# Cross attention on eight cores: ScalarE's copy of a weight piece, whole or in two halves

## The chip, the cores and the metric

The kernel runs on the 8 cores of one Trainium2 chip. Every core does the same program on its own two of the sixteen batch entries, and no core waits for another. The time is that of the slowest core, in microseconds of the device; lower is better. A core has a matrix engine (TensorE, PE in the profile), VectorE (DVE), ScalarE (ACT), GpSimd (POOL) and a sync engine (SP) that here only issues DMAs. The engines run their own instruction lists in order and meet at semaphores.

## The reference, cut to what matters

```python
def _cross_attention(q_in, kv_in, wq, bq, wk, bk, wv, bv, wo, bo, bias_k, bias_v):
    qh = (q_in @ wq + bq).reshape(b, q_len, H, K)          # H = 16 heads, K = 128
    kh = (kv_in @ wk + bk).reshape(b, t, H, K)
    vh = (kv_in @ wv + bv).reshape(b, t, H, K)
    # one more key and value (bias_k, bias_v) per head is appended
    weights = jax.nn.softmax(jnp.einsum('bqhk,bthk->bhqt', qh, kh) / scale, axis=-1)
    ctx = jnp.einsum('bhqt,bthk->bqhk', weights, vh).reshape(b, q_len, H * K)
    return ctx @ wo + bo

# a self-attention layer first, then
x = x + _cross_attention(_layer_norm(x), ctx, layer 1 weights)
x = x + _cross_attention(_layer_norm(x), ctx, layer 2 weights)
x = x + gelu(_layer_norm(x) @ w_fc1 + b_fc1) @ w_fc2 + b_fc2
```

All is in fp32.

## The kernel before, in words

A product of two fp32 matrices is done in three passes (`three_pass`, L144): each factor is cut into a high part `hi` and the rest `lo`, and hi x lo, lo x hi and hi x hi are summed. All weights come in 51 pieces of 128 x 1024 (the first four are half as wide). A piece goes through four engines. The sync engine loads it into one of four `raw` slots, as soon as the piece four places earlier has been used up by VectorE and GpSimd (`load`, L350). ScalarE copies it to `hi` (`split`, L474, with the copy in L481). VectorE subtracts the first 448 columns, lo = raw - hi (L694), and GpSimd the other 576 (L417); both wait for ScalarE's copy through the semaphore `split_hi_act`. TensorE's projections wait for both (`wait_split`). Pieces named `qo` hold the Q and the output weights of two heads (tiles `long_hi`, `long_lo`), pieces `kv` the K and V weights of two heads, and pieces `mlp` a quarter of the last two products (tiles `short_hi`, `short_lo`).

Each of the two cross layers is a loop over 20 steps, `h` from 0 to 19, with one head entering per step and the stages of a head spread over several steps. In step `h` of a layer the engines do, each in this order:

- TensorE (L1119 on): the transposes of head h-3's weights (`head_turned`, L1039), the scores of head h-1 (L1129), the projections of the step (Q of head h, and in the first and last steps a K or V projection of "fill" work), the output product of head h-5 (`head_output`), the weighted values of head h-3 (`head_values`, L1048).
- ScalarE (L621 on): `av_hi`, the high part of the weighted values of head h-4 (L626, waits for L1048 of the step before); the two exponentials of head h-1 (L632, wait for VectorE's maximum of this step); the evacuation of Q (L515) and, where there is one, of K (L508); the copy of the piece that `SPLIT_CROSS` lists for step h+1 (L643, L644).
- VectorE (L867 on): the evacuation of the transposes (L875), the maximum of the scores (L878), `av_lo` (L769, waits for `av_hi`), the reciprocal (L777) and the normalisation of head h-2 (L781, two instructions on 128 x 128, one for each batch entry; the transposes of the next step wait for them), its share of the piece of step h (L694), a V evacuation (L719).
- GpSimd (L454 on): its share of the piece of step h (L417), nothing else.

`SPLIT_CROSS` (L53) says which piece belongs to which step. In layer 0 the odd steps 1 to 13 have a `qo` piece each, steps 2, 14, 16, 18 and 19 a `kv` piece and step 15 a `qo` piece; in layer 1 the odd steps 1 to 13 have a `qo` piece, step 2 a `kv` piece and steps 6, 8, 10 and 12 an `mlp` piece. The order on each engine is that of the program; no planner moves anything. In the profile's names, `v_sb` also stands for tiles that share its memory: the scores' exponentials, the transposed weights and Q.

Of the kernel before, what the change touches and what calls it, by code (L numbers as in the profile page):

```python
# [38 lines left out]
PIECE = 1024  # L39
# [21 lines left out]
def in_steps(split, steps):  # L61

    return [piece for step in range(steps) for piece in split.get(step, [])]


STEPS = H + 4
# [4 lines left out]
HELD = ("wo0", "qo")  # L71
SHORT = [x for x in PIECES if x[0] not in HELD]
LONG = [x for x in PIECES if x[0] in HELD]
RAW_SLOTS, SHORT_SLOTS, LONG_SLOTS = 4, 5, 4
WARM_UPS, WARM_NORM, WARM_TRANSPOSED = 9, 9, 5
HI_ACT = 1024
# [3 lines left out]
def columns(piece, count=PIECE):  # L80

    return count // 2 if piece in HALVES else count
# [74 lines left out]
def build(nc, d, out):  # L157
    with ExitStack() as ctx:
# [103 lines left out]
        def param(ly, which, first=0, count=H):  # L262
            at = SMALL["params"][0] + H * (4 * ly + which) + first
            return small[:, at:at + count]

        def raw_of(piece):
            return raw[NUMBER[piece] % RAW_SLOTS]

        def hi_lo(piece):

            if piece[0] in HELD:
                i = LONG.index(piece) % LONG_SLOTS
                return long_hi[i], long_lo[i]
            i = SHORT.index(piece) % SHORT_SLOTS
            return short_hi[i], short_lo[i]
# [44 lines left out]
        def half_of(tile, u):  # L320

            return tile[:, B * P * (u % 2):B * P * (u % 2) + B * P]
# [8 lines left out]
        def weighted(u):  # L331
            return head_bank(u)[:, B * P:2 * B * P]

        def unit(ly, h):

            return H * ly + h if 0 <= h < H else None
# [64 lines left out]
        @block.gpsimd  # L401
        def _(pool):
            pool.memset(eps[:], EPS).then_inc(const, 1)
            pool.memset(mean_w[:], 1.0 / P).then_inc(const, 1)
            pool.memset(ones[:], 1.0).then_inc(const, 1)

            def split(piece):

                if LO_DVE == PIECE:
                    return  # L410
                hi, lo = hi_lo(piece)
                cut = slice(columns(piece, LO_DVE), columns(piece))
                if HI_ACT > LO_DVE:
                    pool.wait_ge(split_hi_act, NUMBER[piece] + 1)
                if HI_ACT < PIECE:
                    pool.wait_ge(split_hi_dve, NUMBER[piece] + 1)
                pool.tensor_tensor(lo[:, cut], raw_of(piece)[:, cut], hi[:, cut].bitcast(F32), ALU.subtract).then_inc(split_lo_pool, 1)  # L417

            def add_bias(n):

                pool.wait_ge(out_bias_in, 16 * B * (n + 1))
                pool.wait_ge(xn_ready, B * (n + 1))

                pool.wait_ge(hT_lo_ready, KT * (n + 1))
                pool.tensor_tensor(flat(X[:]), flat(X[:]), flat(out_bias[:]), ALU.add).then_inc(bias_added, 1)

            def bias_k(ly):

                if ly:
                    pool.wait_ge(s_done, H * ly)  # L430
                for b in range(B):
                    pool.tensor_copy(k_sb[:, :, b, P:P + 1], param(ly, BIAS_K).rearrange("p (h o) -> p h o", o=1)).then_inc(bias_k_ready, 1)

            for piece in SPLIT_AHEAD:
                split(piece)
            for s in range(UNITS):
                p, b = divmod(s, 2)
                for piece in SPLIT_SELF.get(s, []):
                    split(piece)

                pool.wait_ge(rec0_done, 2 * s + 2)

                pool.wait_ge(normA_done, s + 1)
                factor = rsum[1][:, b, :].rearrange("p (i o) -> p i o", o=1).to_broadcast([P, 2, L])
                pool.tensor_tensor(probs[1][b][:], probs[1][b][:], factor, ALU.mult).then_inc(normB_done, 1)  # L445
                if s == SHIFT_STEP - 2:
                    pool.wait_ge(shift_rows_in, 32)
                    pool.tensor_tensor(shift_diff, shift_rows, shift_off, ALU.subtract).then_inc(shift_ready, 1)
                if s == 4:
                    bias_k(0)  # L450
            for piece in SPLIT_BRIDGE:
                split(piece)
            add_bias(0)
            for ly in range(LAYERS):  # L454
                for h in range(STEPS):
                    for piece in SPLIT_CROSS[ly].get(h, []):
                        split(piece)
                if ly == 0:
                    bias_k(1)
                    for piece in SPLIT_BETWEEN:  # L460
                        split(piece)
                add_bias(ly + 1)

        @block.scalar
        def _(act):
# [8 lines left out]
            def split(piece):  # L474

                i = NUMBER[piece]
                act.wait_ge(raw_in[i % RAW_SLOTS], 16 * (i // RAW_SLOTS + 1))
                wait_slot(act, piece)
                hi, _ = hi_lo(piece)
                cut = slice(0, columns(piece, HI_ACT))  # L480
                act.activation(hi[:, cut], raw_of(piece)[:, cut], ACT.Copy).then_inc(split_hi_act, 1)  # L481

            def evac(job):
# [136 lines left out]
            for ly in range(LAYERS):  # L620
                for h in range(STEPS):  # L621
                    if (u := unit(ly, h - 4)) is not None:
                        act.wait_ge(av_done, u + 1)

                        wait(act, o_done, u - 1)
                        act.activation(half_of(av_hi, u), weighted(u), ACT.Identity, bias=param(ly, BIAS_V, h - 4, 1)).then_inc(av_hi_ready, 1)  # L626
                    if (u := unit(ly, h - 1)) is not None:
                        act.wait_ge(max_done, u + 1)

                        wait(act, t_done, u - 2)  # L630
                        for b in range(B):
                            ins = act.activation(cp[u % 3][:, b, :], SB[u % 2][:, 256 * b:256 * b + P + 1], ACT.Exp,  # L632
                                                 bias=c_nmax[:, u % 3, b:b + 1], accum_out=c_sums[:, u % 3, b:b + 1])
                        ins.then_inc(exp_done, 1)
                    jobs = cross_jobs(ly, h)
                    if h < H:
                        evac(jobs[0])
                    if h == 0:
                        load_table(ACT.Exp)
                    for job in jobs[1:] if h < H else []:  # L640
                        evac(job)

                    for piece in SPLIT_CROSS[ly].get(h + 1, []):  # L643
                        split(piece)  # L644
                    for job in jobs if h >= H else []:
                        evac(job)
                    if ly == 0 and h in NEXT_SHIFT:

                        half = NEXT_SHIFT.index(h)
                        act.wait_ge(v_ready, H // 4 * (half + 1))  # L650
                        load_shift(act, 1, half)

                load_table(ACT.Sqrt)
                evac_next = iter(job for job in (BETWEEN if ly == 0 else []) if job[0] == "K")
                norm_std(ly + 1)
                if ly == 0:
                    evac(next(evac_next))
                    split(SPLIT_BETWEEN[0])
                scale_offset(ly + 1)
                if ly == 0:  # L660
                    evac(next(evac_next))
                    split(SPLIT_BETWEEN[1])
                for job in evac_next:
                    evac(job)
                if ly == LAYERS - 1:
                    load_table(ACT.Gelu)
# [14 lines left out]
        def _(dve):  # L681
            def split(piece):

                i, (hi, lo) = NUMBER[piece], hi_lo(piece)
                if HI_ACT < PIECE:
                    dve.wait_ge(raw_in[i % RAW_SLOTS], 16 * (i // RAW_SLOTS + 1))
                    wait_slot(dve, piece)
                    cut = slice(columns(piece, HI_ACT), columns(piece))
                    dve.tensor_copy(hi[:, cut], raw_of(piece)[:, cut]).then_inc(split_hi_dve, 1)
                    if HI_ACT < LO_DVE:  # L690
                        dve.wait_ge(split_hi_dve, i + 1)
                dve.wait_ge(split_hi_act, i + 1)
                cut = slice(0, columns(piece, LO_DVE))
                dve.tensor_tensor(lo[:, cut], raw_of(piece)[:, cut], hi[:, cut].bitcast(F32), ALU.subtract).then_inc(split_lo_dve, 1)  # L694

# [572 lines left out]
```

## Time and profile before

| | before |
|---|---|
| median of 3 runs | 259.12 us (258.92 to 259.54) |
| profiled execution: time | 259.95 us |
| profiled execution: span of the slowest core | 258.2 us (cores 256.1 to 258.2) |
| busy: TensorE / VectorE / ScalarE / GpSimd | 96% / 73% / 73% / 38% |
| the cross layers in the span | about 127 to 178 us and 190 to 238 us |

The span is the time from the first to the last instruction of a core in the profile; the profiled execution's own time is a little longer. A busy share is an average over stages that have different limits, so the stage in question is read from its own rows: instructions in order of time, and who waited for whom. In the timeline a row gives the start, the length, the engine, the line, and what is written from what; "x2" says that two instructions were merged, and their length is that of both. A bracket at the end is the idle time before the row and what ended it.

### The profile page before, as it was taken

The numbers are of one execution on the slowest core, as the hardware profiler recorded it, in microseconds if no ns is written. First come the engines' busy times: TensorE is split into PE (matmuls) and PEld (weight loads), VectorE is DVE, ScalarE is ACT, GpSimd is POOL, SyncE is SP. The second block draws the span as 40 slices with busy tenths as digits, with TensorE's granted clock in tenths as the row PEclk, the third lists the DMA queues.
The fourth block names the chain that finished last, engine by engine and source line by source line (L and its number), as shares of the span: only waits on it lengthen the run. The fifth ranks groups of instructions, "written<-read, shape, count | busy, mean of one in ns | idle before, by whom it ended". The sixth has DMA issues, their size and how long they took to land.

```text
span 258.2 us, 5740 instructions; the slowest of 8 cores (256.1 to 258.2 us)
## 1 busy us (share of the span) xinstructions
PE 246.9 (96%) x1966; PEld 220.3 (85%) x1966; DVE 187.7 (73%) x449; ACT 188.8 (73%) x493; POOL 97.0 (38%) x82
## 2 busy tenths in 40 slices
PE   6769999999999999999999999999999999999895
PEld 6658977887788878789989999999999999998895
DVE  1456886869577987558766887995957899986631
ACT  5359986879576896665887778976678899965490
POOL 1374564243142635423572222534266255510010
PEclk9979999999999999999999999999999999999999
DMA  6977244732201224162583533345354356700001
GB/s 161 272 204 225 102 140 119 109 89 81 84 17 68 81 86 161 18 230 81 124 260 107 165 110 136 102 167 146 119 165 135 112 178 183 91 3 0 3 1 41
DMA packets 10076, 30.18 MB, mean 117 GB/s; under 512 B 1120, under 2 KB 2880, under 8 KB 10048
## 3 DMA queue, kind: packets, MB, share of 16 engines
q1 hardware_dynamic: 9616, 28.25, 37.4%
q10 hardware_dynamic: 432, 1.57, 2.4%
q8 instruction: 16, 0.26, 0.4%
q14 instruction: 12, 0.10, 0.1%
HBM read 29.54 MB, written 0.28 MB: 115 GB/s over the span
## 4 chain that ended last, share of the span: by engine, by line
PE 69%; DVE 11%; ACT 8%; issue 6%; DMA 3%; SPq 1%; POOL 1%; ACTq 0%
PE bank L146 15%; PE bank L148 12%; PE bank L147 12%; PE bank L1003 6%; PE bank L973 6%; PE bank L988 5%; PE bank L1129 3%; DMA raw<-in_w 3%; PE bank L1048 2%; PE bank L1039 2%; ACT v_sb L632 2%; ACT av_hi L626 2%; DVE av_lo L769 2%; DVE v_sb L781 1%; ACT long_hi L481 1%
## 5 line engine op out<-in xcount | busy, mean ns | idle before, releaser
L417 POOL TENSOR_TENSOR short_lo<-raw,short_hi 128x576 fp32r<-128x576 f32 (+1 forms) x34 | 48.4, 1425 | 59.5 <-ACT short_hi L481 57.3
L417 POOL TENSOR_TENSOR long_lo<-raw,long_hi 128x576 fp32r<-128x576 f32 x17 | 25.6, 1508 | 36.3 <-ACT long_hi L481 36.0
L481 ACT ACTIVATE short_hi<-raw 128x1024 fp32r<-128x1024 f32 (+1 forms) x34 | 34.4, 1011 | 3.9 <-DMA raw<-in_w_halves 2.6
L632 ACT ACTIVATE v_sb<-bank,c_nmax 128x129 f32<-128x129 f32 x64 | 23.0, 366 | 13.5 <-DVE c_nmax L878 13.2
L694 DVE TENSOR_TENSOR short_lo<-raw,short_hi 128x448 fp32r<-128x448 f32 (+1 forms) x34 | 27.8, 817 | 5.0 <-ACT short_hi L481 5.0
L445 POOL TENSOR_TENSOR pB<-pB,rsumB 128x512 f32<-128x512 f32 x16 | 17.0, 1061 | 34.7 <-DVE pA L818 34.7
L805 DVE TENSOR_REDUCE nmaxA<-bank 128x2 f32<-128x512 f32 x16 | 11.0, 688 | 15.3 <-PE bank L973 15.2
L781 DVE TENSOR_SCALAR v_sb<-v_sb,c_rsum 128x128 f32<-128x128 f32 x64 | 21.2, 372 | 1.1
L573 ACT ACTIVATE pA<-bank,nmaxA 128x256 f32<-128x256 f32 x32 | 14.9, 470 | 9.4 <-DVE nmaxA L805 9.2
L146 PE MATMUL bank<-q0h,long_hi 128*128 128x256 f32 x64 | 20.5, 321 | 0.6 <-DVE v_sb L719 0.4
L1129 PE MATMUL bank<-k_sb,v_sb 128*128 128x129 f32 x128 | 19.8, 277 | 0.1
L1048 PE MATMUL bank<-v_sb 128*128 128x128 f32 x128 | 19.5, 274 | 0.0
L146 PE MATMUL bank<-c_lo,short_hi 128*128 128x256 f32 x64 | 19.3, 302 | 0.1
L508 ACT ACTIVATE k_sb<-bank,small 128x256 f32<-128x256 f32 x32 | 13.4, 475 | 7.7 <-PE bank L148 7.6
L146 PE MATMUL bank<-short_lo,c_hi 128*128 128x256 f32 x64 | 18.4, 288 | 0.3 <-ACT k_sb L508 0.3
L146 PE MATMUL bank<-long_lo,av_hi 128*128 128x256 f32 x64 | 18.4, 288 | 0.2 <-DVE av_lo L769 0.2
L626 ACT ACTIVATE av_hi<-bank,small 128x256 fp32r<-128x256 f32 x32 | 15.3, 478 | 4.3 <-PE bank L1048 4.3
L769 DVE SCALAR_TENSOR_TENSOR av_lo<-bank,small,av_hi 128x256 fp32r<-128x256 f32 x32 | 15.3, 479 | 4.0 <-ACT av_hi L626 3.6
L481 ACT ACTIVATE long_hi<-raw 128x1024 fp32r<-128x1024 f32 x17 | 18.0, 1062 | 0.0
L147 PE MATMUL bank<-c_hi,short_lo 128*128 128x256 f32 x64 | 18.0, 281 | 0.0
L147 PE MATMUL bank<-q0h,long_lo 128*128 128x256 f32 x64 | 18.0, 281 | 0.0
L148 PE MATMUL bank<-q0h,long_hi 128*128 128x256 f32 x64 | 18.0, 281 | 0.0
(162 smaller groups left out, 866.2 us busy)
## 6 DMA issues: line engine op xcount, KB each, us to landing
raw<-in_w SPq DMA_DIRECT2D x47, 512.0 KB, 3.5
raw<-in_w_halves SPq DMA_DIRECT2D x4, 256.0 KB, 5.0
v_sb<-shift_dram ACTq DMA_DIRECT2D x2, 512.0 KB, 4.7
u_raw<-in_out_biases SPq DMA_DIRECT2D x6, 128.0 KB, 7.7
shift<-shift_dram SPq DMA_DIRECT2D x1, 512.0 KB, 7.1
shift<-shift_dram ACTq DMA_DIRECT2D x1, 512.0 KB, 5.5
X<-in_x SPq DMA_DIRECT2D x1, 256.0 KB, 3.9
u_raw<-in_u SPq DMA_DIRECT2D x1, 256.0 KB, 4.1
```

What stands on the lines that cost most here:

```text
L146: pe.matmul(out, w_hi, m_lo, start=start, stop=False, skip_group_check=skip)
L147: pe.matmul(out, w_lo, m_hi, start=False, stop=False, skip_group_check=skip)
L148: return pe.matmul(out, w_hi, m_hi, start=False, stop=stop, skip_group_check=skip)
L417: pool.tensor_tensor(lo[:, cut], raw_of(piece)[:, cut], hi[:, cut].bitcast(F32), ALU.subtract).then_inc(split_lo_pool, 1)
L481: act.activation(hi[:, cut], raw_of(piece)[:, cut], ACT.Copy).then_inc(split_hi_act, 1)
L626: act.activation(half_of(av_hi, u), weighted(u), ACT.Identity, bias=param(ly, BIAS_V, h - 4, 1)).then_inc(av_hi_ready, 1)
L632: ins = act.activation(cp[u % 3][:, b, :], SB[u % 2][:, 256 * b:256 * b + P + 1], ACT.Exp, bias=c_nmax[:, u % 3, b:b + 1], accum_out=c_sum ...
L694: dve.tensor_tensor(lo[:, cut], raw_of(piece)[:, cut], hi[:, cut].bitcast(F32), ALU.subtract).then_inc(split_lo_dve, 1)
L769: dve.scalar_tensor_tensor(half_of(av_lo, u), weighted(u), param(ly, BIAS_V, h - 4, 1), half_of(av_hi, u).bitcast(F32), ALU.add, ALU.subtr ...
L781: ins = dve.tensor_scalar(row, row, c_rsum[:, i, b:b + 1], None, ALU.mult)
L1048: ins = pe.matmul(weighted(u)[:, P * b:P * b + P], v_sb[:, b, P * (h - 3):P * (h - 3) + P], cpT[u % 2][:, b, :], start=True, stop=True)
L1129: ins = pe.matmul(SB[u % 2][:, 256 * b:256 * b + P + 1], q_sb[u % 2][:, b, :], k_sb[:, h - 1, b, :], start=True, stop=True)
```

## The change

In the cross layers ScalarE no longer copies a piece with one instruction at the end of step h, but copies its first 512 columns there and its second 512 columns in step h+1, after `av_hi` and before the exponentials. VectorE waits for the first half alone, whose 512 columns hold its 448; GpSimd waits for both. So that one semaphore can count halves, a whole copy elsewhere adds 2 to it and a half adds 1. The number of the copy instructions in the cross layers doubles from 25 to 50; nothing else is added or taken away.

```diff
+HALVED = in_steps(SPLIT_CROSS[0], STEPS) + in_steps(SPLIT_CROSS[1], STEPS)
...
                 if HI_ACT > LO_DVE:
-                    pool.wait_ge(split_hi_act, NUMBER[piece] + 1)
+                    pool.wait_ge(split_hi_act, 2 * NUMBER[piece] + 2)
...
                 cut = slice(0, columns(piece, HI_ACT))
+                act.activation(hi[:, cut], raw_of(piece)[:, cut], ACT.Copy).then_inc(split_hi_act, 2)
+
+            def split_half(piece, half):
+
+                i = NUMBER[piece]
+                if half == 0:
+                    act.wait_ge(raw_in[i % RAW_SLOTS], 16 * (i // RAW_SLOTS + 1))
+                    wait_slot(act, piece)
+                hi, _ = hi_lo(piece)
+                cut = slice(PIECE // 2 * half, PIECE // 2 * (half + 1))
                 act.activation(hi[:, cut], raw_of(piece)[:, cut], ACT.Copy).then_inc(split_hi_act, 1)
...
                         act.activation(half_of(av_hi, u), weighted(u), ACT.Identity, bias=param(ly, BIAS_V, h - 4, 1)).then_inc(av_hi_ready, 1)
+                    for piece in SPLIT_CROSS[ly].get(h, []):
+                        split_half(piece, 1)
                     if (u := unit(ly, h - 1)) is not None:
                         act.wait_ge(max_done, u + 1)
...
                     for piece in SPLIT_CROSS[ly].get(h + 1, []):
-                        split(piece)
+                        split_half(piece, 0)
...
-                dve.wait_ge(split_hi_act, i + 1)
+                dve.wait_ge(split_hi_act, 2 * i + (1 if piece in HALVED else 2))
```

## Rows read from the trace of the kernel before

**Rows 1.** The page: the span, and the busy shares of the engines.

```profile
span 258.2 us, 5740 instructions; the slowest of 8 cores (256.1 to 258.2 us)
...
PE 246.9 (96%) x1966; PEld 220.3 (85%) x1966; DVE 187.7 (73%) x449; ACT 188.8 (73%) x493; POOL 97.0 (38%) x82
```

**Rows 2.** Waits of PEld, 128 to 239 us: us in total, times, longest.

```profile
PEld bank L1039 <- DVE v_sb L781: 2.9, 11, 0.3
```

**Rows 3.** The chain of waits, whole run: start, us, what.

```profile
127.58 0.95 ACT long_hi L481
...
151.17 0.48 DVE av_lo L769
...
151.80 0.48 issue
```

**Rows 4.** Timeline of TensorE, pairs of steps in both layers: start, us, engine, line.

```profile
149.84 0.38 PE L1039 MATMUL bank<-small,v_sb 128*128 128x128 f32 x2
...
152.61 0.44 PE L1039 MATMUL bank<-small,v_sb 128*128 128x128 f32 x2
...
153.25 0.36 PE L146 MATMUL bank<-q0h,long_hi 128*128 128x256 f32 x1
...
168.67 0.44 PE L1039 MATMUL bank<-small,v_sb 128*128 128x128 f32 x2
...
227.21 0.38 PE L1039 MATMUL bank<-small,v_sb 128*128 128x128 f32 x2
```

**Rows 5.** Timeline of VectorE, steps 5 and 9 of layer 0.

```profile
141.32 0.48 DVE L781 TENSOR_SCALAR v_sb<-v_sb,c_rsum 128x128 f32<-128x128 f32 x2
...
150.70 0.43 DVE L878 TENSOR_REDUCE c_nmax<-bank 128x2 f32<-128x258 f32 x1
...
151.76 0.80 DVE L781 TENSOR_SCALAR v_sb<-v_sb,c_rsum 128x128 f32<-128x128 f32 x2
152.47 0.61 DVE L694 TENSOR_TENSOR long_lo<-raw,long_hi 128x448 fp32r<-128x448 f32 x1
```

**Rows 6.** Timeline of GpSimd, pieces of steps 5 and 9 of layer 0.

```profile
139.51 1.43 POOL L417 TENSOR_TENSOR long_lo<-raw,long_hi 128x576 fp32r<-128x576 f32 x1 [4.63 <-ACT long_hi L481]
...
150.84 1.43 POOL L417 TENSOR_TENSOR long_lo<-raw,long_hi 128x576 fp32r<-128x576 f32 x1 [3.92 <-ACT long_hi L481]
```

**Rows 7.** Normalisations in steps 8 and 9: min/median/max ns, first and last start.

```profile
L781 DVE TENSOR_SCALAR v_sb<-v_sb,c_rsum x2: 283/286/289, 149.1 to 149.3; 128x128 f32<-128x128 f32 x2
...
L781 DVE TENSOR_SCALAR v_sb<-v_sb,c_rsum x2: 275/436/598, 151.8 to 152.3; 128x128 f32<-128x128 f32 x2
```

**Rows 8.** Timeline of ScalarE, from step 8 to step 10 of layer 0.

```profile
149.35 0.47 ACT L515 ACTIVATE v_sb<-bank,small 128x256 f32<-128x256 f32 x1
149.70 1.06 ACT L481 ACTIVATE long_hi<-raw 128x1024 fp32r<-128x1024 f32 x1
150.65 0.48 ACT L626 ACTIVATE av_hi<-bank,small 128x256 fp32r<-128x256 f32 x1
151.16 0.37 ACT L632 ACTIVATE v_sb<-bank,c_nmax 128x129 f32<-128x129 f32 x1
...
155.06 1.06 ACT L481 ACTIVATE long_hi<-raw 128x1024 fp32r<-128x1024 f32 x1
```

**Rows 9.** Timeline of ScalarE, start of the run: one of the 512-column copies.

```profile
9.73 0.63 ACT L481 ACTIVATE short_hi<-raw 128x512 fp32r<-128x512 f32 x1 [1.32 <-DMA raw<-in_w_halves]
10.27 0.58 ACT L497 ACTIVATE k0h<-bank 128x512 fp32r<-128x512 f32 x1
```

**Rows 10.** Timeline of ScalarE, step 5 of either layer.

```profile
139.41 0.47 ACT L626 ACTIVATE av_hi<-bank,small 128x256 fp32r<-128x256 f32 x1
...
203.47 0.47 ACT L626 ACTIVATE av_hi<-bank,small 128x256 fp32r<-128x256 f32 x1
```

**Rows 11.** Loads: the page's DMA issues (median us to landing); waits for them.

```profile
raw<-in_w SPq DMA_DIRECT2D x47, 512.0 KB, 3.5
...
ACT short_hi L481 <- DMA raw<-in_w: 1.3, 1, 1.3
```

## The prediction

> **What bounds the kernel now.** I read the busy shares first: TensorE is busy 96% of a 258.2 us span [rows 1]. So nothing is won unless a wait of TensorE goes, and anything that makes it wait longer is paid in full. Next I read the waits of TensorE's weight loads between 128 and 239 us, the two cross layers: the wait that repeats is the transposes (L1039) for VectorE's normalisation (L781), 11 times, 2.9 us [rows 2]. That is the whole stock that a better order could win in the steady steps.
>
> Then the question is why the normalisation is late. The chain of waits goes through ScalarE's copy and `av_hi` to `av_lo` at 151.17, then has 0.48 us of "issue" at 151.80, inside the normalisation [rows 3]. "Issue" means that the profile names no cause, so I looked at all engines from 149 to 156 us, one odd and one even step of layer 0. TensorE's transposes are at 149.84, the next at 152.61 [rows 4]: 2.77 us, of which one wait of 2.9 / 11 = 0.26 us [rows 2], so 2.51 of work. VectorE issues the normalisation at 151.76, but the two instructions take 0.80 us [rows 5]. GpSimd's subtraction of the same weight piece runs from 150.84 to 152.27 [rows 6]. In the step before, where GpSimd is idle, each half of the normalisation takes 283 to 289 ns; here one takes 598 ns [rows 7]. So VectorE stands still until about 0.31 us later, 152.07, which is 1.23 us after GpSimd's start. I read this as one engine blocking the other, and the normalisation ending 1.71 us after GpSimd started (152.55 - 150.84), whatever else is ready.
>
> The Trainium skill, page "SBUF — State Buffer", section "Who interferes with whom", says that VectorE's two-port operations and GpSimd share a port pair and that the one that issues first keeps it for its whole instruction. The trace agrees on the order; the 598 ns show the pair free again 0.2 us before the recorded end of GpSimd's span. By the rule's full block both kernels would shift alike, and the difference below would stay.
>
> So the hidden step of the cycle is GpSimd's start. It follows the end of ScalarE's copy by 0.08 us (149.70 + 1.06 = 150.76, then 150.84) [rows 6, 8]. From GpSimd's start S the cycle is: normalisation done at S + 1.71, VectorE's own subtraction from S + 1.63 [rows 5], the evacuation and the maximum behind it, exponentials, Q, and the next copy at 155.06 = S + 4.22 [rows 8]; then 1.06 + 0.08 to the next S. That makes 5.36 us; the copies are 5.36 apart (155.06 - 149.70). The sum closes without `av_hi` in it: the printed chain is only a near tie.
>
> **The change, part by part.**
>
> *The copy in two.* GpSimd still waits for both halves; VectorE's subtraction (448 columns) waits for the first alone. A 512-column copy of this line takes 0.63 us and the next instruction starts 0.54 us after it (9.73 to 10.27) [rows 9]; the whole takes 1.06, its successor starts after 0.95 [rows 8]. Bounds for a half inside the cross layers: half of the whole (0.475 and 0.53) below, the measured half (0.54 and 0.63) above. I take the upper, as it is the same shape and line.
>
> *The second half behind `av_hi`.* In the steady step the first half starts at 149.70 as the whole did, and `av_hi` can start at 150.24 instead of 150.65 (its values are done some 0.6 us after TensorE's values of the step before, which end ahead of the transposes of 149.84). A 128x256 operation occupies ScalarE 0.35 us (149.35 to 149.70) [rows 8], so the second half runs from 150.59 to 151.22 and GpSimd starts at 151.30 instead of 150.84: +0.46 us (lower bound 0.30). ScalarE is free for the exponentials at 151.13; they wait for the maximum, which ends at 151.13 (150.70 + 0.43) [rows 5], so they lose nothing. Idle time of ScalarE hides the half itself; without that cover it would cost up to 0.54 us more per piece.
>
> *What the earlier `av_hi` buys.* `av_lo` is at 151.17 because the maximum before it on VectorE ends at 151.13 [rows 3, 5]. It gains at most about 0.12 us (VectorE's start-to-start of the maximum is near 0.35), and the normalisation would be asked for at 151.64. GpSimd, started at 151.30, still has the pair. So the gain is zero, and the normalisation moves with GpSimd.
>
> *The new cycle.* From S: 4.22 to the first half, 0.54, 0.35, 0.63, 0.08 = 5.82 us for two steps against 5.35 to 5.36. TensorE's own work for two is 2 x 2.51 = 5.0, so the rest is its wait. The order between normalisation and GpSimd holds: TensorE's transposes follow S by 1.77 (152.61 - 150.84), those of the next step by 2.51 more, and the normalisation is ready 1.80 after these (151.64 - 149.84): S + 6.08, with GpSimd at S + 5.82, 0.26 us ahead.
>
> *Where it starts and ends, layer 0.* The first steady piece is that of step 5. Its `av_hi` waits for TensorE and stays at 139.41 [rows 10]; the second half follows, and GpSimd starts at 139.41 + 0.35 + 0.63 + 0.08 = 140.47 instead of 139.51 [rows 6], so that it still holds VectorE at 141.32, where the normalisation was free before (0.48 us) [rows 5]. Five cycles (steps 7 to 15) later S is 140.47 + 5 x 5.82 = 169.57, TensorE's transposes 169.57 + 1.77 = 171.34 instead of 168.67 [rows 4]: **+2.67**. In the even steps of the last pairs, which also carry pieces, the same cycle runs once more, interleaved, with the same length. Behind step 16 TensorE has the projections of the next layer, and all shifts together.
>
> *Layer 1.* Step 5: `av_hi` stays at 203.47 [rows 10], GpSimd starts at 204.53, which I take to hold the normalisation as in layer 0. Four cycles (steps 7 to 13): 204.53 + 23.28 = 227.81, transposes 229.58 instead of 227.21 [rows 4]: **+2.37**.
>
> *The first steps.* In steps 1 to 3 no `av_hi` stands between the halves. Two halves occupy 1.08 against 0.95 in the chain at 127.58 [rows 3]: **+0.13** once (zero by the lower bound); behind it TensorE has fill work.
>
> *Edits at nothing.* The semaphore counts, doubled, add no instruction. In steps 18 and 19 the second half waits behind `av_hi` for TensorE and GpSimd's part lands up to 2.4 us later, but those pieces feed projections between the layers, which come later still. The sync engine reloads a raw slot when GpSimd is done, so loads move by the same 0.5 us; four slots at 2.7 us or more a piece leave over 10 us, a load lands in 3.5, and ScalarE's only wait on such a load is 1.3 us, at the start [rows 11]. If that cover went, a late load would hold ScalarE.
>
> **Sum.** 2.67 + 2.37 + 0.13 = 5.2 us. On the profiled execution (span 258.2, time 259.95) that is a span of 263.4 and a time of 265.1. That execution lies 0.8 above the median; on the median of 259.12 it is **264.3 us**. With the lower bound of a half the same sum has cycles of 5.66: first starts at 140.37 and 204.43, ends at 170.44 and 228.84 for TensorE, so +1.77 + 1.63, no 0.13, or 262.5.
>
> **Rivals.**
> *Faster.* The 0.48 of issue is no block by GpSimd, and the printed chain is right: copy, `av_hi`, `av_lo`, normalisation. Then `av_hi` comes 0.41 earlier and the 2.9 us of waits go: 256.2 to 256.4. For it: the chain as printed, and the near tie of `av_lo` with `av_hi`. Against: a 283 ns instruction takes 598 only with GpSimd at work [rows 7]. Chance 0.10.
> *The normalisation gets ahead of GpSimd.* The lead is 0.26 us; if it turns into a lag of 0.2, TensorE's 11 waits go, but GpSimd waits for the normalisation (0.49) or also for VectorE's subtraction (0.61), ends 0.8 to 1.4 us later than in the forecast's cycle, and the Q projection waits for its piece: it is at 153.25 [rows 4], 0.98 behind the end of GpSimd's subtraction at 152.27. Then some 0.2 to 0.65 us per pair at nine pairs: 261 to 265. It decides in the same direction. Chance 0.08.
> *No change.* The slip of GpSimd shrinks below TensorE's slack (a half much cheaper than its row, `av_hi` not delaying it): 258.7 to 259.6. Against: both halves and `av_hi` are in series by the program. Chance 0.06.
> *Forecast* 0.76.
>
> **How the numbers follow.** A measurement tells some 0.2%, 0.5 us, from nothing. Faster 0.10, same 0.06, slower 0.84 (forecast and flipped order). Range 261.0 to 265.8: it takes in the lower bound, the flipped order and 1.5 us above for pairs that I took as hidden; it leaves out the fast and the unchanged case.
>
> **What would show it.** Right: in odd steps GpSimd starts 0.08 behind the second half; the first instruction of a normalisation grows from 598 to about 1,200 ns; the waits of L1039 rise from 2.9 to some 8 us; copies 5.8 apart; `av_hi` earlier without gain. Wrong: copies 5.1 apart and no waits of L1039 (faster), or new waits of the projections on GpSimd (flipped order).

## The result, and the profile after

| | before | changed |
|---|---|---|
| median | 259.33 us (258.92 to 260.13, 4 runs) | 263.95 us (263.63 to 263.99, 4 runs) |
| ratio | | 1.0171, 95% interval 1.0145 to 1.0198 |
| profiled execution: span of the slowest core | 258.2 us | 262.1 us |

The change made the kernel slower by 4.6 us. The forecast was 264.3 us. In the changed file the lines are numbered anew: the copy in halves is L492, the whole copy L482, `av_hi` L637, the exponentials L645, GpSimd's subtraction L418, VectorE's L707, the normalisation L794, the transposes L1052.

The page of the changed kernel; busy shares hardly move [rows 1].

```profile
span 262.1 us, 5771 instructions; the slowest of 8 cores (260.1 to 262.1 us)
...
PE 248.4 (95%) x1966; PEld 221.7 (85%) x1966; DVE 193.4 (74%) x449; ACT 191.2 (73%) x518; POOL 96.6 (37%) x82
```

Waits of the weight loads of the changed kernel in the cross layers (us in total, times, longest): they answer to [rows 2], where this wait was 2.9 us, 11 times.

```profile
PEld bank L1052 <- DVE v_sb L794: 8.0, 16, 1.0
```

The chain of waits of the changed kernel, one normalisation. The "issue" inside it was 0.48 us in [rows 3].

```profile
150.91 0.04 DVE v_sb L794
150.95 1.06 issue
152.01 0.28 DVE v_sb L794
152.29 0.04 issue
152.34 0.44 PE bank L1052 x2
```

ScalarE's timeline in the changed kernel, steps 8 to 10 of layer 0; it answers to [rows 8].

```profile
148.99 0.64 ACT L492 ACTIVATE long_hi<-raw 128x512 fp32r<-128x512 f32 x1
149.51 0.48 ACT L637 ACTIVATE av_hi<-bank,small 128x256 fp32r<-128x256 f32 x1
149.86 0.64 ACT L492 ACTIVATE long_hi<-raw 128x512 fp32r<-128x512 f32 x1
150.44 0.37 ACT L645 ACTIVATE v_sb<-bank,c_nmax 128x129 f32<-128x129 f32 x1
...
154.78 0.64 ACT L492 ACTIVATE long_hi<-raw 128x512 fp32r<-128x512 f32 x1
```

GpSimd's timeline, the same steps [rows 6].

```profile
150.58 1.42 POOL L418 TENSOR_TENSOR long_lo<-raw,long_hi 128x576 fp32r<-128x576 f32 x1 [4.38 <-ACT long_hi L492]
156.38 1.42 POOL L418 TENSOR_TENSOR long_lo<-raw,long_hi 128x576 fp32r<-128x576 f32 x1 [4.38 <-ACT long_hi L492]
```

VectorE's timeline, the same steps [rows 5].

```profile
149.98 0.43 DVE L891 TENSOR_REDUCE c_nmax<-bank 128x2 f32<-128x258 f32 x1
150.32 0.48 DVE L782 SCALAR_TENSOR_TENSOR av_lo<-bank,small,av_hi 128x256 fp32r<-128x256 f32 x1
...
150.91 1.37 DVE L794 TENSOR_SCALAR v_sb<-v_sb,c_rsum 128x128 f32<-128x128 f32 x2
152.20 0.61 DVE L707 TENSOR_TENSOR long_lo<-raw,long_hi 128x448 fp32r<-128x448 f32 x1
```

The same two normalisation instructions apart (min/median/max in ns), to be held against [rows 7].

```profile
L794 DVE TENSOR_SCALAR v_sb<-v_sb,c_rsum x2: 274/725/1176, 150.9 to 152.0; 128x128 f32<-128x128 f32 x2
```

`av_hi` starts 0.52 us behind the first half instead of 0.95 behind the whole copy, and `av_lo` no longer waits for it. But GpSimd starts 1.59 us after the copying began (150.58 - 148.99) instead of 1.14 (150.84 - 149.70). VectorE asks for its normalisation 0.33 us after GpSimd's start (150.91) instead of 0.92, and the first instruction takes 1,176 ns instead of 598. The normalisation ends at 152.29, 1.71 us after GpSimd's start, as before. GpSimd's starts are 5.80 us apart.

Where the time came from, by the starts of the scores (L1129 before, L1142 after) on core 6 of both executions:

```
stretch                                  before                       after                        difference
layer 0, step 1 to step 3                126.01 to 132.17 =  6.16     125.59 to 131.43 =  5.84     -0.32
layer 0, step 3 to step 5                132.17 to 138.64 =  6.47     131.43 to 137.94 =  6.51     +0.04
layer 0, step 5, to layer 1, step 1      138.64 to 190.45 = 51.81     137.94 to 192.48 = 54.54     +2.73
layer 1, step 1 to step 5                190.45 to 202.70 = 12.25     192.48 to 204.81 = 12.33     +0.08
layer 1, step 5 to step 14               202.70 to 226.62 = 23.92     204.81 to 231.11 = 26.30     +2.38
```

They sum to 4.9 us. Of the third stretch, 2.78 us have come by the scores of step 16, and nothing is added behind it (-0.05). What lies outside them (-0.4 at the start up to step 1, +0.3 at the end) differs by such amounts between cores of one execution too.

### The profile page after: what moved, and what is told of

The parts are those of the page before. It is cut to its first block, busy times and chain, and to the rows that moved or that the text cites. A ratio compares the mean times of both kernels' runs of the same rounds, so it can differ in the third digit from the quotient of the medians.

```text
span 262.1 us, 5771 instructions; the slowest of 8 cores (260.1 to 262.1 us)
## 1 busy us (share of the span) xinstructions
PE 248.4 (95%) x1966; PEld 221.7 (85%) x1966; DVE 193.4 (74%) x449; ACT 191.2 (73%) x518; POOL 96.6 (37%) x82
## 4 chain that ended last, share of the span: by engine, by line
PE 75%; DVE 10%; issue 5%; ACT 4%; DMA 3%; SPq 1%; POOL 1%; ACTq 0%
PE bank L147 16%; PE bank L149 13%; PE bank L148 13%; PE bank L1016 6%; PE bank L986 6%; PE bank L1001 5%; PE bank L1061 4%; PE bank L1142 4%; PE bank L1052 4%; DMA raw<-in_w 3%; DVE v_sb L794 2%; DVE av_lo L782 1%; DVE v_sb L888 1%; DVE short_lo L707 1%; PE bank L1188 1%
## 5 line engine op out<-in xcount | busy, mean ns | idle before, releaser
L418 POOL TENSOR_TENSOR short_lo<-raw,short_hi 128x576 fp32r<-128x576 f32 (+1 forms) x34 | 48.7, 1435 | 57.2 <-ACT short_hi L482 37.9
L418 POOL TENSOR_TENSOR long_lo<-raw,long_hi 128x576 fp32r<-128x576 f32 x17 | 24.9, 1464 | 42.7 <-ACT long_hi L492 41.4
L645 ACT ACTIVATE v_sb<-bank,c_nmax 128x129 f32<-128x129 f32 x64 | 23.0, 366 | 15.6 <-DVE c_nmax L891 14.9
L707 DVE TENSOR_TENSOR short_lo<-raw,short_hi 128x448 fp32r<-128x448 f32 (+1 forms) x34 | 27.2, 800 | 4.3 <-ACT short_hi L482 4.3
L794 DVE TENSOR_SCALAR v_sb<-v_sb,c_rsum 128x128 f32<-128x128 f32 x64 | 28.4, 485 | 1.1
L482 ACT ACTIVATE short_hi<-raw 128x1024 fp32r<-128x1024 f32 (+1 forms) x24 | 23.7, 989 | 3.0 <-DMA raw<-in_w_halves 2.0
L1142 PE MATMUL bank<-k_sb,v_sb 128*128 128x129 f32 x128 | 19.8, 277 | 0.3 <-ACT v_sb L526 0.2
L637 ACT ACTIVATE av_hi<-bank,small 128x256 fp32r<-128x256 f32 x32 | 15.3, 477 | 5.5 <-PE bank L1061 5.5
L492 ACT ACTIVATE long_hi<-raw 128x512 fp32r<-128x512 f32 x30 | 18.6, 635 | 0.1
L149 PE MATMUL bank<-q0h,long_hi 128*128 128x256 f32 x64 | 18.0, 281 | 0.0
```

The source lines that it names most:

```text
L149: return pe.matmul(out, w_hi, m_hi, start=False, stop=stop, skip_group_check=skip)
L794: ins = dve.tensor_scalar(row, row, c_rsum[:, i, b:b + 1], None, ALU.mult)
L1142: ins = pe.matmul(SB[u % 2][:, 256 * b:256 * b + P + 1], q_sb[u % 2][:, b, :], k_sb[:, h - 1, b, :], start=True, stop=True)
```

## The experiments

The theory is that of the prediction: GpSimd's start sets the cycle, because VectorE's normalisation stands still while GpSimd subtracts. The rivals that the runs were to tell apart from it: the price is that of the added instructions (A), of the place in front of the exponentials (B, D), of ScalarE's changed order as such (C), or it is `av_hi` that counts (E). Ratios are to the kernel before, run on the same chip beside them (median 259.46 us for the first four experiments, 259.76 for the last two). In the code, "..." marks what is left out, and comments are added.

**The cut without the move.**

```diff
                     for piece in SPLIT_CROSS[ly].get(h + 1, []):
                         split_half(piece, 0)
+                        split_half(piece, 1)
...
-                    for piece in SPLIT_CROSS[ly].get(h, []):
-                        split_half(piece, 1)
```

> Both halves of a piece at the end of step h, one directly behind the other: the cut into two without the move. Theory (GpSimd's start sets the cycle, through VectorE's normalisation, which stands still while GpSimd subtracts): GpSimd starts 0.54 + 0.63 - 1.06 = 0.11 us later than in the kernel before, a cycle of two steps is 5.46 to 5.47 us instead of 5.35 (changed kernel: 5.80), six such shifts in layer 0 and five in layer 1 make +1.2, less 0.3 won at step 2 of layer 0 (GpSimd no longer held up by VectorE there): about +0.9 on the kernel before, ratio 1.003 to 1.004. Rival A (the loss is the price of 25 more instructions on ScalarE): nearly all of the loss stays, ratio 1.014 or more. Rival B (the loss comes from the place in front of the exponentials): no loss, ratio 1.000 or below.

Measured: 260.12 us, ratio 1.0023 (1.0005 to 1.0040). GpSimd's timeline of this kernel:

```profile
149.95 1.42 POOL L418 TENSOR_TENSOR long_lo<-raw,long_hi 128x576 fp32r<-128x576 f32 x1 [4.01 <-ACT long_hi L492]
155.38 1.42 POOL L418 TENSOR_TENSOR long_lo<-raw,long_hi 128x576 fp32r<-128x576 f32 x1 [4.01 <-ACT long_hi L492]
```

The cycle is 5.43 us, against 5.46 expected, and the ratio is a little below the expected 1.003 to 1.004, which the interval takes in. With the 25 added instructions the kernel loses 0.6 us net, of the 4.6 (the 0.3 won in the first steps is in it); A falls as the main cause. B's bound (1.000) lies just outside the interval, so this run alone speaks against it only weakly; the swapped version below decides on it.

**The move without the cut.**

```diff
                     for piece in SPLIT_CROSS[ly].get(h, []):
-                        split_half(piece, 1)
+                        split(piece)
...
-                    for piece in SPLIT_CROSS[ly].get(h + 1, []):
-                        split_half(piece, 0)
...
-                dve.wait_ge(split_hi_act, 2 * i + (1 if piece in HALVED else 2))
+                dve.wait_ge(split_hi_act, 2 * i + 2)
```

VectorE thus waits for the whole copy again, as in the kernel before.

> The piece is copied whole, by one instruction of 1024 columns, in step h+1 behind av_hi and before the exponentials: the move without the cut. Theory: av_hi can start when TensorE's values are done, about 4.54 us after GpSimd's start, the copy 0.35 later, and GpSimd 1.06 + 0.08 behind that: a cycle of about 6.03 us, 0.23 longer than in the changed kernel, ratio to the kernel before 1.025 to 1.030 (about 266 us). Rival A (the price is in the added instructions): fewer instructions than the changed kernel, so no slower than it, ratio 1.017 or below.

Measured: 267.32 us, ratio 1.0292 (1.0260 to 1.0324). GpSimd's timeline of this kernel:

```profile
152.36 1.41 POOL L418 TENSOR_TENSOR long_lo<-raw,long_hi 128x576 fp32r<-128x576 f32 x1 [4.61 <-ACT long_hi L482]
158.39 1.41 POOL L418 TENSOR_TENSOR long_lo<-raw,long_hi 128x576 fp32r<-128x576 f32 x1 [4.62 <-ACT long_hi L482]
```

A cycle of 6.03 us, as expected, with fewer instructions than the changed kernel: A's bound (1.017) is passed. What costs is that the columns GpSimd waits for are copied behind `av_hi`; the cut softens it.

**GpSimd idle in five steps.** The changed kernel, with VectorE doing the whole subtraction in steps 5 to 13 of layer 0.

```diff
+ALONE = [("qo", 0, j) for j in range(3, 8)]
...
-                if LO_DVE == PIECE:
+                if piece in ALONE:
                     return                                  # GpSimd
...
-                cut = slice(0, columns(piece, LO_DVE))
+                cut = slice(0, PIECE if piece in ALONE else columns(piece, LO_DVE))    # VectorE
```

> The changed kernel, but in steps 5, 7, 9, 11 and 13 of layer 0 VectorE subtracts all 1024 columns (it waits for both halves) and GpSimd nothing; ScalarE's order is as changed. Theory (normalisation held up by GpSimd): with GpSimd idle in these steps both instructions of the normalisation take under 0.3 us, TensorE's waits at the transposes of steps 6 to 14 (0.35 + 0.54 + 0.54 + 0.56 + 0.77 = 2.8 us in the changed kernel) go although VectorE has 0.6 us more to do per pair, and the cycle there is TensorE's own, 5.0 to 5.1: about 2.8 us faster than the changed kernel, ratio to before 1.005 to 1.008; layer 1 stays as in the changed kernel. Rival C (the loss is in ScalarE's order itself, exponentials and Q later): the cycles of layer 0 stay near 5.8, ratio 1.017 or above, as VectorE has more to do.

Measured: 262.40 us, ratio 1.0108 (1.0070 to 1.0146), some 1.6 us better than the changed kernel. The normalisations from 146 to 158 us (L796 in this kernel), min/median/max in ns:

```profile
L796 DVE TENSOR_SCALAR v_sb<-v_sb,c_rsum x8: 283/285/290, 148.3 to 156.5; 128x128 f32<-128x128 f32 x8
```

Waits of TensorE's weight loads in both cross layers, and VectorE's subtraction:

```profile
PEld bank L1054 <- DVE v_sb L796: 4.2, 12, 0.5
PEld bank L149 <- DVE long_lo L709: 1.6, 5, 0.4
```

```profile
150.90 0.48 DVE L796 TENSOR_SCALAR v_sb<-v_sb,c_rsum 128x128 f32<-128x128 f32 x2
151.30 1.22 DVE L709 TENSOR_TENSOR long_lo<-raw,long_hi 128x1024 fp32r<-128x1024 f32 x1
```

With GpSimd idle no normalisation takes over 290 ns, under the changed order on ScalarE: this is the direct proof that the 1,176 ns are GpSimd's doing. The ratio lies below C's bound (1.017), so C falls. Of the 12 waits for the normalisation 10 lie in layer 1, where the kernel is as changed; of the five normalisations with GpSimd idle only the first is still waited for, 0.16 us. Yet the gain is smaller than expected: the cycle falls to some 5.4 us and not to 5.0 to 5.1. The rows say why: VectorE's subtraction now takes 1.22 us and ends so late that the Q projection (L149) waits for it, 5 times, 1.6 us.

**The shares swapped.** ScalarE's order as changed; GpSimd takes the columns that are copied first (576), VectorE those copied second (448).

```diff
-                    pool.wait_ge(split_hi_act, 2 * NUMBER[piece] + 2)
+                    pool.wait_ge(split_hi_act, 2 * NUMBER[piece] + (1 if piece in HALVED else 2))
...
-                cut = slice(PIECE // 2 * half, PIECE // 2 * (half + 1))
+                cut = (slice(0, FIRST), slice(FIRST, PIECE))[half]          # FIRST = 576
...
-                dve.wait_ge(split_hi_act, 2 * i + (1 if piece in HALVED else 2))
-                cut = slice(0, columns(piece, LO_DVE))
+                dve.wait_ge(split_hi_act, 2 * i + 2)
+                cut = slice(FIRST, PIECE) if piece in HALVED else slice(0, columns(piece, LO_DVE))
```

> The changed kernel with the shares swapped in the cross layers: the first part copied is 576 columns and is GpSimd's, the second, behind av_hi, is 448 columns and VectorE's. ScalarE's order is as changed, with the same number of instructions. Theory: GpSimd starts behind the first part, some 0.69 + 0.08 us after the end of Q instead of 1.60, and is done with the shared resource about 1.23 us later, just before the normalisation is asked for; TensorE's waits at the transposes (2.9 us before, 8.0 changed) nearly go, the cycle is TensorE's 5.0 to 5.1, ratio to before 0.986 to 0.992 (255.8 to 257.3 us). Rivals A and C (instructions or order on ScalarE): as slow as the changed kernel, ratio 1.014 to 1.020.

Measured: 256.91 us, ratio 0.9893 (0.9859 to 0.9927): 2.5 us faster than the kernel before and 7 us faster than the changed one, with as many instructions on ScalarE in the same order. Waits of TensorE's weight loads, then ScalarE, GpSimd and VectorE in step 9 (L493 is the copy, L419 GpSimd's, L795 the normalisation):

```profile
PEld bank L1053 <- DVE v_sb L795: 0.8, 3, 0.4
```

```profile
148.85 0.69 ACT L493 ACTIVATE long_hi<-raw 128x576 fp32r<-128x576 f32 x1
149.42 0.48 ACT L638 ACTIVATE av_hi<-bank,small 128x256 fp32r<-128x256 f32 x1
149.78 0.59 ACT L493 ACTIVATE long_hi<-raw 128x448 fp32r<-128x448 f32 x1
```

```profile
149.62 1.43 POOL L419 TENSOR_TENSOR long_lo<-raw,long_hi 128x576 fp32r<-128x576 f32 x1 [3.61 <-ACT long_hi L493]
```

```profile
150.77 0.56 DVE L795 TENSOR_SCALAR v_sb<-v_sb,c_rsum 128x128 f32<-128x128 f32 x2
```

GpSimd starts 0.77 us after the copying began, lets VectorE go some 1.2 us later, and the normalisation is held for less than 0.1 us. The transposes of the two next steps follow at 151.50 and 154.02, 2.52 us apart, TensorE's own pace (2.51 in the prediction). The second part stands in front of the exponentials here too, and the kernel gains: B falls as well.

**The cut at 768 columns.**

```diff
-                cut = slice(PIECE // 2 * half, PIECE // 2 * (half + 1))
+                cut = (slice(0, 768), slice(768, PIECE))[half]
```

> The changed kernel with the cut at 768 columns: the first part (end of step h) is 768 columns, the second (behind av_hi, before the exponentials) 256. Theory: GpSimd needs both parts, and first part, av_hi and second part stand in series, 0.75 + 0.35 + 0.42 instead of 0.54 + 0.35 + 0.63: the cycle stays 5.80 us. Only where av_hi waits for TensorE anyway (the first steady piece of either layer) GpSimd starts 0.21 us earlier, 0.4 us in all: ratio to before 1.013 to 1.018 (changed kernel 1.017). Rival D (what costs is the length of the second part in front of the exponentials): half as long, half the loss, ratio 1.008 to 1.010, and cycles of 5.6.

Measured: 264.65 us, ratio 1.0204 (1.0182 to 1.0226), a little above the expected 1.013 to 1.018. GpSimd's timeline of this kernel, a steady pair and step 18:

```profile
150.84 1.42 POOL L418 TENSOR_TENSOR long_lo<-raw,long_hi 128x576 fp32r<-128x576 f32 x1 [4.38 <-ACT long_hi L492]
156.64 1.42 POOL L418 TENSOR_TENSOR long_lo<-raw,long_hi 128x576 fp32r<-128x576 f32 x1 [4.37 <-ACT long_hi L492]
...
177.76 1.43 POOL L418 TENSOR_TENSOR short_lo<-raw,short_hi 128x576 fp32r<-128x576 f32 x1 [5.37 <-ACT short_hi L492]
```

The cycle is 5.80 us with a second part half as long: D falls. From step 5 on each layer wins the 0.21 us that were expected, but between step 16 of layer 0 and step 1 of layer 1 the kernel loses 0.85 us on the changed one. There the new order made a race of its own. VectorE's subtraction of step 18 in this kernel, and in the changed one, followed by GpSimd's in the changed one:

```profile
177.82 1.86 DVE L707 TENSOR_TENSOR short_lo<-raw,short_hi 128x448 fp32r<-128x448 f32 x1
```

```profile
177.53 0.61 DVE L707 TENSOR_TENSOR short_lo<-raw,short_hi 128x448 fp32r<-128x448 f32 x1
```

```profile
177.69 1.74 POOL L418 TENSOR_TENSOR short_lo<-raw,short_hi 128x576 fp32r<-128x576 f32 x1 [5.55 <-ACT short_hi L492]
```

In the changed kernel VectorE is first by 0.16 us and GpSimd is the one that takes longer (1.74). Here GpSimd is first by 0.06 us and VectorE takes 1.86 instead of 0.61; the same happens in step 19, where the layer norm is queued behind it on VectorE. This is the rule of the Trainium skill cited in the prediction ("SBUF — State Buffer", "Who interferes with whom"): the order of issue decides who is blocked. The trace agrees, at a margin of 0.06 us. That these two rows cost the whole 0.85 us is argued from their place, not shown by a run.

**Shares swapped, both parts at the end of step h.** The edit of the swapped version and that of the first experiment together, so that `av_hi` comes behind both parts.

> Shares swapped as in the version with GpSimd on the first 576 columns, but both parts at the end of step h, one behind the other, so that av_hi comes behind both. Theory: GpSimd starts as early as in that version, behind the first part; av_hi comes at about 1.1 us after Q, 0.15 later than in the kernel before, and the normalisation is asked for some 0.2 us later, which TensorE's slack takes up: cycle 5.0 to 5.2, ratio to before 0.988 to 0.993, TensorE's waits at the transposes 0.5 to 2 us. Rival E (what helps in the swapped version is av_hi's earlier start): no gain, ratio 0.998 or above.

Measured: 258.12 us, ratio 0.9947 (0.9927 to 0.9967). GpSimd's and VectorE's timelines of this kernel:

```profile
150.00 1.44 POOL L419 TENSOR_TENSOR long_lo<-raw,long_hi 128x576 fp32r<-128x576 f32 x1 [3.69 <-ACT long_hi L493]
155.12 1.43 POOL L419 TENSOR_TENSOR long_lo<-raw,long_hi 128x576 fp32r<-128x576 f32 x1 [3.69 <-ACT long_hi L493]
```

```profile
150.23 0.43 DVE L891 TENSOR_REDUCE c_nmax<-bank 128x2 f32<-128x258 f32 x1
150.78 0.48 DVE L782 SCALAR_TENSOR_TENSOR av_lo<-bank,small,av_hi 128x256 fp32r<-128x256 f32 x1
...
151.38 0.48 DVE L794 TENSOR_SCALAR v_sb<-v_sb,c_rsum 128x128 f32<-128x128 f32 x2
```

The cycle is 5.12, inside the expected 5.0 to 5.2, and the normalisation is not held at all (0.48). Yet the ratio is a little above the expected 0.988 to 0.993: `av_lo` starts 0.55 us after the maximum, instead of 0.34 in the swapped version, and TensorE's slack does not take all of that up (the cycle there is 5.03). So E is wrong as the main cause, but not void: once GpSimd is out of the way, `av_hi`'s earlier start is worth about 1 us of the swapped version's 2.5 (0.9 by the medians, 1.4 by the ratios).

## Why the prediction was right, and where it was wrong

- **What bounds the kernel** (GpSimd's start, through a hold on the normalisation that no wait names): right. It rested on one pair of rows, 283 against 598 ns. The run with GpSimd idle shows the cause and the swapped version the cure.
- **The half copy**: the upper bound, which I took, was right (0.64 us in the cross layers, the next start 0.52 behind; 0.63 and 0.54 were used). Hence the cycle of 5.80 for 5.82.
- **Layer 0, +2.67**: +2.73 from step 5 on. This contains 0.23 us that I had not foreseen: between steps 11 and 13 GpSimd's starts are 6.03 apart, not 5.80, since ScalarE's first half starts 0.24 us later than Q allows. The late start is there on all eight cores, and in all six versions with the cut, but neither in the kernel before nor in the version without the cut. What it is stays open. Without it the cycles give about +2.5, so this term was sized a little high, and that it met the measured value so closely is in part luck.
- **Layer 1, +2.37**: +2.38.
- **The first steps, +0.13**: wrong in sign, -0.32 up to step 3 of layer 0. The step that failed is the sentence that two halves occupy more of the chain at 127.58 and nothing else there changes. I had seen that VectorE waits for the first half alone, but not used it. GpSimd's subtraction of step 1, in the kernel before and in the changed one:

```profile
128.61 1.85 POOL L417 TENSOR_TENSOR long_lo<-raw,long_hi 128x576 fp32r<-128x576 f32 x1 [1.76 <-ACT long_hi L481]
```

```profile
127.50 1.42 POOL L418 TENSOR_TENSOR long_lo<-raw,long_hi 128x576 fp32r<-128x576 f32 x1 [1.84 <-ACT long_hi L492]
```

  Before, VectorE's share of that piece was issued at nearly the same time (128.56), and GpSimd took 0.43 us longer. The Q projection of step 2 starts 0.10 us behind GpSimd's end in both kernels (at 130.56 and at 129.02). With the first half VectorE is done earlier (126.93 to 127.56), and the hold is gone. The runs bear this out: the same stretch takes 5.83 us with both halves at the end of step h, but 6.18 with the whole copy behind `av_hi`, where GpSimd's row is 1.84 us long.
- **`av_hi` earlier, worth nothing**: right for the changed kernel; the last experiment shows that the same shift is worth about 1 us where GpSimd does not stand behind it.
- **The sum**: 5.2 against 4.6 measured by the medians. The first steps account for most of the difference (0.13 against -0.32). The other terms were sized to within 0.1 us, the first of them with the 0.23 us of unknown origin in it.
- **The rivals**: the fast one took the printed chain as right, and that chain leaves GpSimd out. No change would have needed GpSimd's slip to stay below TensorE's slack; it was 0.45 us (0.46 expected). The normalisation did not get ahead of GpSimd in the steady steps, where GpSimd was first by 0.33 us (0.26 expected). A like race between the two did turn, at another place and the other way round, in the version cut at 768.

## What to carry to other kernels

When an instruction without a wait takes twice its usual time, or the chain shows "issue" inside a pair of equal instructions, look at what the other engines run at that moment, for VectorE at GpSimd first; here no list of waits named it. A step that is cut in two should first feed the engine whose work blocks others: here a like cut and the same order cost 4.6 us with GpSimd on the second part and gained 2.5 us with GpSimd on the first. What counted was when GpSimd had the last column it needs, not when the first consumer could start.

## What was not expected of the hardware

VectorE goes on about 1.23 us after GpSimd's recorded start although GpSimd's row is 1.42 to 1.43 us long: the normalisation ends 1.71 us after that start in the kernel before (150.84 to 152.55) and in the changed one (150.58 to 152.29); in the other steady steps of both layers it is 1.69 to 1.72 us. And a lead of 0.06 us between two engines decided over 1.25 us of VectorE's time (0.61 against 1.86).
